# A six-layer windowed-attention kernel: q before k, rotation ahead of scaling, weights in six transfers

### Which function is being tuned?

```python
def attn_layer(x, Wqkv, qs, ksc, Wo):          # 16 heads of 64, windows of 32 tokens
    q, k, v = jnp.split(x @ Wqkv, 3, -1)
    ...
    q = l2norm(q) * qs
    k = l2norm(k) * ksc
    q = q * cos * scale + rotate_half(q) * sin * scale
    k = k * cos * inv + rotate_half(k) * sin * inv
    out = local_attention(q, k, v)             # this window and the one before it
    return out @ Wo

def ffn_layer(x, g, bln, W1, b1, W2, b2):
    mu = x.mean(-1, keepdims=True)
    var = ((x - mu) ** 2).mean(-1, keepdims=True)
    xn = (x - mu) / jnp.sqrt(var + 1e-05) * g + bln
    a, gate = jnp.split(xn @ W1 + b1, 2, -1)
    return a * jax.nn.gelu(gate, approximate=False) @ W2 + b2

for i in range(DEPTH):
    x = attn_layer(shift_tokens(x), Wqkv[i], q_scale[i], k_scale[i], Wo[i]) + x
    x = ffn_layer(shift_tokens(x), ln_g[i], ln_b[i], W1[i], b1[i], W2[i], b2[i]) + x
```

### What was edited?

- The order in a pair of units is turned: q comes first, k second (`K, Q = 1, 0`).
- VectorE rotates the first bank of the q or k at hand before it scales the one ahead of it.
- The row's shifted input is issued between the two halves of q's transfers.
- The q, k and v weights of a layer come in six transfers, one for each of six units, instead of one.
- ScalarE copies the heads ahead of the values in even units, and the values ahead of the second square in odd ones; the table for gelu is loaded one unit earlier.
- The gain and bias of the normalised row go from VectorE to GpSimd, and the multiplication before it goes ahead of the residual sum.

```diff
-K, Q = 0, 1
+K, Q = 1, 0
...
+QKV_CUTS = 6
...
-            def load_qkv(layer):
-                sp.dma_start(wraw, wqkv[layer, :, :]).then_inc(wqkv_in, 16)
+            def load_qkv(layer, cut):
+                cols = slice(cut * (3 * INNER // QKV_CUTS), (cut + 1) * (3 * INNER // QKV_CUTS))
+                sp.dma_start(wraw[:, cols], wqkv[layer, :, cols]).then_inc(wqkv_in, 16)
...
-            def place(i):
+            def place(i, pair):
...
-                for pair in range(2):
-                    for a in range(2):
...
+                for a in range(2):
...
-                if b == 1 and u == 0 and layer + 1 < DEPTH:
+                if b == 1 and 8 - QKV_CUTS <= u and layer + 1 < DEPTH:
                     need(sp, p["split"], piece(layer, 3, V))
-                    load_qkv(layer + 1)
+                    load_qkv(layer + 1, u - 8 + QKV_CUTS)
...
-                if b == 1 and u == 0 and 0 < layer < DEPTH:
+                if b == 1 and u == 1 and 0 < layer < DEPTH:
                     need(sp, p["fa_mm"], 3 * (n - 1))
                     load_w1(layer)
...
                 if 0 <= i - 1 < 2 * NG:
-                    place(i - 1)
+                    place(i - 1, 0)
                 if u == 1 and 0 <= n - 1 < ROWS:
                     shift_row(n - 1)
+                if 0 <= i - 1 < 2 * NG:
+                    place(i - 1, 1)
...
             def gelu(m):
-                act.preload_act_table_set("gelu_and_others")
...
-                act.preload_act_table_set("natural_log_exp_and_others")
...
                 if u == 6:
                     gelu(m)
+                    act.preload_act_table_set("natural_log_exp_and_others")
...
                     rnorm(i - 1)
+                if un % 2 and 0 <= pi + 1 < NG:
+                    values_out(pi + 1, 1)
+                if u == 5 and 0 <= n - 1 < ROWS:
+
+                    act.preload_act_table_set("gelu_and_others")
                 if 0 <= i < 2 * NG:
                     square_second(i)
-                if 0 <= pi + 1 < NG:
-                    values_out(pi + 1, un % 2)
                 if 0 <= un - 1 < NU:
                     heads_out(un - 1)
+                if un % 2 == 0 and 0 <= pi + 1 < NG:
+
+                    values_out(pi + 1, 0)
...
             def centred(m):
                 need(dve, xf_in, 32 * (m + 1))
                 need(dve, p["fmean_mm"], m + 1)
+                need(dve, p["xh_pool"], m)
...
-                need(dve, p["fmul_dve"], m + 1)
-                need(dve, p["fa_mm"], 3 * m)
-                dve.tensor_scalar(xh, fxc, lp[:, layer, L_G:L_G + 1], lp[:, layer, L_B:L_B + 1], ALU.mult, ALU.add) \
-                   .then_inc(p["xh_dve"], 1)
...
+                if u == 4 and 0 <= m < ROWS:
+                    normed_row(m)
                 if u == 4 and 0 <= m - 1 < ROWS:
                     result(m - 1)
...
                     sums(un)
+                if 0 <= i < 2 * NG:
+                    rotation_first(i)
                 if 0 <= i - 1 < 2 * NG:
                     scale(i - 1)
-                if 0 <= i < 2 * NG:
-                    rotation_first(i)
                 row_work(n, u)
...
+            def gained_row(m):
+                layer = m // B
+                need(pool, p["fmul_dve"], m + 1)
+                need(pool, p["fa_mm"], 3 * m)
+                pool.tensor_scalar(xh, fxc, lp[:, layer, L_G:L_G + 1], lp[:, layer, L_B:L_B + 1], ALU.mult, ALU.add) \
+                    .then_inc(p["xh_pool"], 1)
...
                     square_sum(i)
                     rotate(i)
+                if u == 4 and 0 <= n - 1 < ROWS:
+                    gained_row(n - 1)
                 next_weights(n, u)
```

More of the change, by code:

```diff
@@ L257, in program @@
                   "sq_first sq_act log_act rn_act v_out exp_act pt_out o_out xs_hi_act fsq_act fln_act frs_act gelu_act "
-                  "max_dve sub_dve sum_dve rec_dve rot_second rot_dve scale_dve resid_dve fxc_dve fmul_dve xh_dve hh_dve fres_dve "
+                  "max_dve sub_dve sum_dve rec_dve rot_second rot_dve scale_dve resid_dve fxc_dve fmul_dve xh_pool hh_dve fres_dve "
                   "split_hi split sqadd rotadd norm_pool xs_lo_pool")
@@ L309, in place @@
                 need(sp, p["scale_dve"], i + 1)
-                for pair in range(2):
-                    for a in range(2):
[L312 to L318, removed]
+                for a in range(2):
+                    if i % 2 == K:
+                        sp.dma_start(kb[64 * a:64 * a + 64, pi % 2, pair, WIN:], kst[64 * pair:64 * pair + 64, a, :]) \
+                            .then_inc(k_in, 16)
+                        continue
+                    for h in range(2):
+                        to, of = 64 * a + HALF * h, 64 * pair + HALF * h
+                        sp.dma_start(qbd[to:to + HALF, pi % 2, pair, h, :], qst[of:of + HALF, a, :]).then_inc(q_in, 16)
             def shift_values(pi):
@@ L355, in _ @@
             sp.dma_start(lp, lparams.rearrange("l p c -> p l c")).then_inc(lp_in, 16)
-            load_qkv(0)
+            for cut in range(QKV_CUTS):
+                load_qkv(0, cut)
             load_out(0)
@@ L480, in project @@
                 n, g = pi // GROUPS, pi % GROUPS
-                if kind == K:
+                if kind == Q:
                     need(pe, p["split"], piece(n // B, g, KQ))
@@ L579, in gate @@
                     need(pe, w1_in, 16 * (m // B + 1))
-                    need(pe, p["xh_dve"], m + 1)
+                    need(pe, p["xh_pool"], m + 1)
                     need(pe, p["fres_dve"], m)
@@ L1253, in normed_row @@
             def normed_row(m):
-                layer = m // B
                 need(dve, p["frs_act"], m + 1)
                 dve.tensor_tensor(fxc, fxc, frs, ALU.mult).then_inc(p["fmul_dve"], 1)
-                need(dve, p["fmul_dve"], m + 1)
-                need(dve, p["fa_mm"], 3 * m)
-                dve.tensor_scalar(xh, fxc, lp[:, layer, L_G:L_G + 1], lp[:, layer, L_B:L_B + 1], ALU.mult, ALU.add) \
-                   .then_inc(p["xh_dve"], 1)
             def result(m):
@@ L1284, in row_work @@
                     residual(m)
-                if u == 4:
-                    normed_row(m)
                 if u == 6:
@@ L1453, in normalise @@
                     .then_inc(p["norm_pool"], 1)
+            def gained_row(m):
[4 more added lines that the diff above has]
+                    .then_inc(p["xh_pool"], 1)
             def split_weights(layer, g, part):
-                need(pool, wqkv_in, 16 * (layer + 1))
+                need(pool, wqkv_in, 16 * QKV_CUTS * (layer + 1))
                 last = GROUPS * (B * layer - 1) + g
```

### What did one profiled run look like?

One profiled execution on the slowest core, in us unless ns is written; L12 is line 12 of the kernel. 1 busy time (PEld: TensorE's weight loads), 2 busy tenths in 40 slices (PEclk: granted clock), 3 DMA queues, 4 the chain that ended last, 5 costly groups with the idle time before them and its releaser, 6 DMA issues.

```text
span 2057.2 us, 59103 instructions
## 1 busy us (share of the span) xinstructions
PE 1838.6 (89%) x23984; PEld 1238.7 (60%) x24176; DVE 1598.7 (78%) x2353; ACT 1344.9 (65%) x2323; POOL 1235.1 (60%) x1085
## 2 busy tenths in 40 slices
PE   6176889999899999999999999989999999789997
PEld 2034666666666666666666666666666666426774
DVE  3745878888788887888878888878888888348997
ACT  4344777777677776777667767776777767464444
POOL 1764656775556865658755677556776665103764
PEclk9679999999999999999999999999999999999999
DMA  4002454444544445443453444444444444110000
GB/s 126 0 0 55 111 134 104 104 102 109 137 107 99 101 121 135 108 107 97 119 141 95 99 108 107 128 113 107 108 108 111 108 109 100 46 48 0 1 1 21
DMA packets 110937, 187.12 MB, mean 91 GB/s; under 512 B 25678, under 2 KB 43724, under 8 KB 109772
## 3 DMA queue, kind: packets, MB, share of 16 engines
q1 hardware_dynamic: 110668, 183.32, 35.7%
HBM read 21.76 MB, written 1.05 MB: 11 GB/s over the span
## 4 chain that ended last, share of the span: by engine, by line
PE 39%; DVE 19%; ACT 18%; issue 10%; POOL 9%; DMA 3%; SPq 2%; DVEq 0%; ACTq 0%; POOLq 0%
DVE arena L1206 7%; PE bank L562 6%; DVE arena L1225 4%; PE bank L551 4%; POOL arena L1446 3%; POOL arena L1447 3%; PE bank L495 3%; PE bank L522 2%; PE bank L730 2%; PE bank L720 2%; PE bank L534 2%; ACT arena L903 2%; ACT arena L884 2%; DMA arena<-xres 2%; PE bank L470 2%
## 5 line engine op out<-in xcount | busy, mean ns | idle before, releaser
L1206 DVE SCALAR_TENSOR_TENSOR arena<-bank,arena 128x512 f32<-128x512 f32 x768 | 539.3, 744 | 111.2 <-POOL arena L1447 60.4
L1451 POOL TENSOR_TENSOR arena<-arena 128x512 f32<-128x512 f32 x192 | 200.6, 1045 | 501.9 <-DVE arena L1241 501.9
L903 ACT ACTIVATE arena<-bank 64x512 f32<-64x512 f32 x384 | 227.4, 592 | 124.1 <-PE bank L534 121.3
L1446 POOL TENSOR_TENSOR arena<-arena 128x512 f32<-128x512 f32 x192 | 247.2, 1287 | 51.7 <-DVE arena L1206 39.2
L551 PEld LDWEIGHTS bank<-arena 128*64 128x64 f32 x6144 | 194.7, 138 | 128.0 <-issue 122.1
L1447 POOL TENSOR_TENSOR arena<-arena 128x512 f32<-128x512 f32 x192 | 256.2, 1334 | 0.0
L1436 POOL TENSOR_TENSOR arena<-arena 128x512 f32<-128x512 f32 x192 | 245.7, 1280 | 10.4 <-ACT arena L879 10.4
L1225 DVE SCALAR_TENSOR_TENSOR arena<-bank,arena 128x1024 f32<-128x1024 f32 x192 | 232.1, 1209 | 16.5 <-ACT bank L886 11.8
L522 PE MATMUL bank<-arena 128*32 128x64 f32 x12288 | 215.2, 223 | 11.3 <-DMA arena<-arena 11.3
L551 PE MATMUL bank<-arena 128*64 128x64 f32 x6144 | 221.2, 225 | 1.1 <-ACT arena L903 1.1
L522 PEld LDWEIGHTS bank<-arena 128*32 128x32 f32 x12288 | 184.5, 111 | 60.9 <-issue 52.1
(11 more groups left out here) (243 smaller groups left out, 3746.9 us busy)
## 6 DMA issues: line engine op xcount, KB each, us to landing
arena<-arena SPq DMA_DIRECT2D x384, 128.0 KB
arena<-arena SPq DMA_DIRECT2D x768, 64.0 KB, 2.0
arena<-arena SPq DMA_DIRECT2D x96, 384.0 KB, 3.6
arena<-in_wqkv SPq DMA_DIRECT2D x6, 1536.0 KB, 8.2
arena<-arena SPq DMA_DIRECT2D x96, 96.0 KB, 3.5
arena<-in_wo SPq DMA_DIRECT2D x6, 512.0 KB, 4.9
xraw<-xres SPq DMA_DIRECT2D x24, 128.0 KB, 3.2
arena<-xres SPq DMA_DIRECT2D x24, 128.0 KB, 2.6
```

Source lines behind the costliest of these rows:

```text
L903: ins = act.activation(pts[rows, :, k, :], bank[6][rows, :].rearrange("p (j c) -> p j c", j=4), ACT.Copy)
L1206: return dve.scalar_tensor_tensor(t4[:, o, :], bank[a][:, :], lp[:, i // 2 // GROUPS // B, gain:gain + 1], rot_s[:, at_ + t, :], ALU.mult, ...
L1446: pool.tensor_tensor(dst[:, 0, :], t4[:, 0, :], t4[:, 1, :], ALU.subtract)
L1451: pool.tensor_tensor(probs[:, un % 2], probs[:, un % 2], rc[:, un % 2, :, None].to_broadcast([128, UW, 2 * WIN]), ALU.mult) \
```

### How fast was the old version?

| what | number |
|---|---|
| time, median of 3 runs | 2060.15 us (2057.97 to 2062.15) |
| the profiled execution, its own time | 2059.06 us |
| its span | 2057.2 us |
| TensorE matmuls busy | 1838.6 us, 89% |
| VectorE busy | 1598.7 us, 78% |
| ScalarE busy | 1344.9 us, 65% |
| GpSimd busy | 1235.1 us, 60% |
| the two products of a bank, line 1206, each | 744 ns |
| scaling of a q or k, line 1225, each | 1209 ns |
| the two sums of a rotation on GpSimd, lines 1446 and 1447, each | 1287 and 1334 ns |
| transfers of 64 KB (those of q), issue to landing | 2.0 us (median) |

### Did it help?

New time over old: 0.970, so faster.

The changed kernel takes 1997.88 us (median of 4 runs, 1996.76 to 2001.0) against 2060.29 us, a ratio of 0.970 with a 95% interval of 0.9683 to 0.9717: 62 us less, and just below the low end of the forecast range.

The account below looks back on a forecast made before the run. TensorE, working through its list in order and busy 89% of the span, was taken to bound the kernel. Waits ended of 57 us less 33 us of new costs gave 24 us less: 2036 us, range 2000 to 2070 us.

Parts of the forecast that it names:

- 57 us of waits ended: TensorE's waits that the change was to end: about 46 us in the 1260 us read, 57 us over 24 rows.
- The 33 us charged against it: New costs set against the 57 us: 17 us for the row's input, 16 us for q's staging and the normalised row.
- 17 us for a later row's input: In unit 1 the row's transfer goes behind four of q's transfers and lands later: 0.7 us a row, 17 us.
- 16 us for q's staging and the normalised row: q's staging comes free later for GpSimd's next rotation, and the normalised row reaches TensorE later: 16 us for both.
- The loop that was named as the way to 2090 us: Two-unit loop from q's scaling to VectorE's next: 66.4 us a row against 65, ending near 2090 us; slower 0.21.
- The six transfers of the q, k and v weights: Weights in six parts should take most of TensorE's 13.6 us of waits for the row's shifted input, in four waits.
- The rotation's order: VectorE's rotation ahead of the scaling ends TensorE's 9.3 us of waits for the rotation in the 1260 us read.
- The heads' copy: Going ahead of the values' copy in even units takes one 0.6 us copy from the chain: 18 of 22.0 us.
- The earlier table load only shifts ScalarE's time.: On ScalarE, loading gelu's table earlier only shifts that engine's time; no gain was counted.
- The scores' wait for q's transfers: Scores wait for k's four transfers instead of q's eight, which took 6.36 us to issue; such waits are 5.7 us.
- The normalising step on GpSimd: Moving a normalising step to GpSimd frees VectorE, which is not the limit; no gain was counted.

### Why was the prediction wrong?

The forecast was 2036 us, 24 us less, from 57 us of waits ended and 33 us of new costs; 62 us were measured.

The cause: a row's work on TensorE waits less, in three places. First, q ahead of k, alone in the kernel before, took 2035.82 us, 23.5 us less: the row's shifted input no longer stands so close behind the transfer of the q, k and v weights, and the rows with such a load, which took about 70 us, take 65.5 us. Second, the chain from gelu's table load over the norm, VectorE's scaling and its rotation to the next projection no longer ends last in unit 7: with gelu's table loaded right ahead of gelu again and the scaling ahead of the rotation again, the changed kernel took 2026.68 us, 29 us more, and the stretch from unit 7's scores to the next row's went from 8.40 to 9.68 us. Either of the two parts alone shortens it enough: put back singly they cost 3.5 and 2 us, hardly more than the noise. Third, with the values' copy put back ahead of the heads' copy the changed kernel took 2017.43 us, 20 us more; the same order alone in the kernel before is worth 4 us at most (2056.41 us). The three overlap and can't be added to the 62 us: 23.5 + 29 + 20 is 72.5 us.

- *The 33 us charged against it*, 17 us for a later row's input and 16 us for q's staging and the normalised row. This is the step that failed: the lists of waits show a few us in their place. The row's input does go later behind four of q's transfers, but the mean waited 2.2 us for it in the 19 rows from 300 to 1560 us, and not 0.7 us on each row: in the row read, its first half was issued 2.5 us later against the scores, its second only 1.1 us, and the wait was 0.48 us. GpSimd does wait for q's staging, in the kernel after (total, times, longest):

```profile
POOL arena L1452 <- DMA arena<-arena: 20.7, 31, 1.7
```

  but little of it reaches TensorE: from 300 to 1560 us its waits for the rotation are gone, and those for GpSimd come to 1.4 us in three. For the normalised row it waited once in the whole run, 1.5 us. The loop that was named as the way to 2090 us (q's scaling, its transfers, GpSimd's next rotation, VectorE's) thus delays GpSimd by up to 1.7 us, and TensorE only here and there. The charge that was really there was not in the sum: the feed-forward weights go in unit 1 instead of unit 0, right ahead of k's transfers, and the scores waited 9.5 us in six waits (260 to 1700 us), the five of 1 us and more for the last of these. With the q, k and v weights in one transfer the waits were 8.4 us; with the feed-forward weights back in unit 0 too they were 0.5 us, and the kernel took 1992.1 us.
- *57 us of waits ended.* That this is near the 62 us measured is luck, since its terms are wrong. The six transfers of the q, k and v weights were to end the mean's wait for the row's input: with one transfer in the changed kernel it took 1996.53 us, with all weights as before 1992.1 us, and with q first alone, in the kernel before, none of these waits was left from 260 to 1700 us. So q's order had ended most of it. Only in the first row with a load did a wait of over 1 us stay, 2.1 us and 2.8 us in the two runs (0.2 us with six transfers). The rotation's order was to bring 9.3 us: put back by itself it cost 2 us. The mean's wait also cost more than its own length, since the granted clock was 0.50 for 4 us behind one. The heads' copy was to bring 18 of 22.0 us, of which some 9 us were no wait but a matmul missing in the trace (0.16 us in each of 56 waits); alone it brought 4 us at most, as the rotation's wait rose from 11.4 to 19.6 us. A wait that stands on a chain is worth its length only if the next thing on that chain isn't late too.
- *"The earlier table load only shifts ScalarE's time."* Wrong. Alone in the kernel before it shortened the stretch from unit 7 on from 9.46 to 8.58 us, and lost that again (2065.66 us) because the values' copy, now behind the load, held the gate up for 31.5 us in all. In the changed kernel, with the values' copy ahead of it, it is one of the two parts that stand in for each other.
- *The scores' wait for q's transfers.* It ended, but with q first alone the rows without a load of weights won next to nothing: unit 3 became 0.41 us shorter and unit 4 0.36 us longer.
- *The normalising step on GpSimd.* It was not tried by itself, so what it is worth stays open. It is not what shortened unit 7: with the table load and the rotation's order put back it was still on GpSimd, and that stretch was 9.68 us.

Matmul busy time would have misled here. The Trainium skill, in "Perfetto Trace Analysis", section Identifying the Most-Contended Engine, says that it is no good measure of how close TensorE is to its peak rate, since pipelined matmuls look smaller in the trace. The trace agrees that it is a poor measure: with the copies' new order alone in the kernel before TensorE was busy for 1869.6 us, after the whole change for 1852.0 us, with the same 24176 matmuls. On the table load, "ScalarE: Activation LUTs", section What ACT_TABLE_LOAD costs, also of the Trainium skill, gives about 1283 ns for the load and about 1380 ns for a drain with it. With the table load and the rotation's order put back the trace shows a load of 1.28 us from 1018.22 us on and gelu at 1019.51 us, 0.01 us behind it, so no drain of that size is seen here and the measurement decides.

### What carries over to other kernels?

Where several engines run the same list in step, undo parts in pairs before calling any of them worthless: two parts that shorten the same chain hide each other, and a part alone may only move the wait to the next link. Look at which rows are long before averaging a wait: a wait on five of the 24 rows, behind one big transfer, was worth 23.5 us, and it was ended by changing what is issued ahead of that transfer, without cutting it. Look the other way too at what a transfer that was moved now stands ahead of: the feed-forward weights, moved by one unit, held up the scores. Before a short wait that recurs is counted, compare it with the same gap where nothing holds the engine: 0.16 us of each wait for the heads' copy was a matmul that the trace lacks. A new cost that is found on another engine's list counts only once the engine that sets the end is shown to wait for it.

### What did the runs show of the hardware?

After a wait of 2.67 us (a stretch of 3 us with 0.35 us of matmuls), TensorE's granted clock was 0.50 for 4 us and 0.84 over the next 7 us, and the mean's two matmuls there took 2.08 us where they take 1.12 us elsewhere. The five rows with a load of the q, k and v weights had a wait of 2.7 to 4.1 us each. Four of them took 69.7 to 70.7 us, 4 to 5 us longer than the rows without a load; the fifth took 68.0 us.

The last of k's transfers, 128 KB, took 5.6 us to land where 341 KB of weights had been issued 2.6 us ahead of it; the median of such transfers is 2.9 us.
